# wq, wk and wv stored as one contiguous stretch for each load

**Profiler page.** The page is one execution under the profiler, slowest core; times in us unless marked ns, Lnnn a source line. Parts: engine busy times, 40 slices in busy tenths (PEclk is TensorE's granted clock), DMA queues, the critical chain, the costliest instruction groups (busy, mean ns, idle before and its releaser), DMA issues.

```text
span 114.8 us, 3106 instructions
## 1 busy us (share of the span) xinstructions
PE 109.6 (95%) x854; PEld 106.0 (92%) x854; DVE 87.6 (76%) x349; ACT 86.0 (75%) x349; POOL 65.5 (57%) x106
## 2 busy tenths in 40 slices
PE   6996999999999989999999999999999999999991
PEld 6894999899998989999999999999999999989980
DVE  1019888569889697797979797977979786979973
ACT  4006925997948979898989789898989888997330
POOL 2005735855362965775676578657756766259341
PEclk9999999999999999999999999999999999999999
DMA  3999999960000200031005000400310050013034
GB/s 102 271 276 412 427 389 409 410 248 3 0 6 0 91 0 3 6 128 55 0 0 183 0 0 16 166 0 0 139 44 0 0 183 3 0 60 123 0 137 137
DMA packets 6391, 12.70 MB, mean 111 GB/s; under 512 B 624, under 2 KB 3184, under 8 KB 6256
## 3 DMA queue, kind: packets, MB, share of 16 engines
q1 hardware_dynamic: 6096, 12.36, 29.5%
q10 hardware_dynamic: 288, 0.26, 0.7%
HBM read 8.42 MB, written 2.10 MB: 92 GB/s over the span
## 4 chain that ended last, share of the span: by engine, by line
PE 76%; DVE 7%; ACT 6%; DMA 5%; issue 2%; SPq 1%; POOL 1%; ACTq 0%; DVEq 0%
PE o_ps L416 8%; PE o_ps L418 7%; PE o_ps L417 7%; PE s_ps L416 7%; PE s_ps L417 7%; PE s_ps L418 7%; PE g_ps L476 6%; DMA wqt_sb<-in_wq_p 5%; PE f_ps L506 4%; ACT probs L690 4%; PE g_ps L489 3%; PE f_ps L416 2%; PE g_ps L430 2%; PE s_ps L602 1%; DVE wq_mean L1056 1%
## 5 line engine op out<-in xcount | busy, mean ns | idle before, releaser
L690 ACT ACTIVATE probs<-s_ps,neg_max,rstd 128x77 f32<-128x77 f32 x112 | 45.4, 428 | 4.0 <-DVE neg_max L927 3.9
L817 POOL TENSOR_TENSOR probs<-probs,recip 128x308 f32<-128x308 f32 x27 | 19.0, 703 | 23.4 <-DVE recip L933 23.4
L690 ACT ACTIVATION_READ_ACCUMULATOR probs<-s_ps,neg_max,rstd 128x1 f32 x112 | 24.3, 217 | 0.0
L416 PE MATMUL o_ps<-u_hi,pt_hi 128*128 128x256 f32 (+1 forms) x80 | 22.7, 284 | 0.2 <-DVE pt_lo L938 0.2
L418 PE MATMUL o_ps<-u_lo,pt_hi 128*128 128x256 f32 (+1 forms) x80 | 22.4, 280 | 0.0
L417 PE MATMUL o_ps<-u_hi,pt_lo 128*128 128x256 f32 (+1 forms) x80 | 22.3, 279 | 0.0
L416 PE MATMUL s_ps<-a_hi,xt_hi 128*128 128x308 f32 x64 | 22.1, 345 | 0.0
L418 PE MATMUL s_ps<-a_lo,xt_hi 128*128 128x308 f32 x64 | 19.4, 303 | 0.0
L417 PE MATMUL s_ps<-a_hi,xt_lo 128*128 128x308 f32 x64 | 19.4, 303 | 0.0
L416 PEld LDWEIGHTS o_ps<-u_hi,pt_hi 128*128 128x128 f32 (+1 forms) x80 | 15.0, 188 | 0.6 <-DVE pt_lo L938 0.6
L417 PEld LDWEIGHTS o_ps<-u_hi,pt_lo 128*128 128x128 f32 (+1 forms) x80 | 15.1, 189 | 0.0
(11 more groups left out here) (190 smaller groups left out, 271.3 us busy)
## 6 DMA issues: line engine op xcount, KB each, us to landing
xt_sb<-in_xt_p SPq DMA_DIRECT2D x4, 512.0 KB, 12.0
x_sb<-in_x_p SPq DMA_DIRECT2D x4, 512.0 KB, 13.0
x_sb<-x_tr SPq DMA_DIRECT2D x7, 256.0 KB, 2.4
out<-y_sb SPq DMA_DIRECT2D x6, 256.0 KB, 2.3
wqt_sb<-in_wq_p SPq DMA_DIRECT2D x4, 256.0 KB, 6.4
wo_sb<-in_wo_p SPq DMA_DIRECT2D x1, 1024.0 KB, 10.5
wk_sb<-in_wk_p SPq DMA_DIRECT2D x1, 512.0 KB, 4.0
wv_sb<-in_wv_p SPq DMA_DIRECT2D x1, 512.0 KB, 8.6
```

The lines of the kernel that those rows point to most:

```text
L416: pe.matmul(out_ap, hi, rhs_hi, start=first, stop=False)
L690: e = act.activation(probs_of(t)[:, par, h * TK:(h + 1) * TK], s_ps[:, 2 * par + half, (h - half * H // 2) * TK:(h - half * H // 2 + 1) * TK],
L817: pool.tensor_tensor(rows, rows, recip[:, par, hs].unsqueeze(2).broadcast_to([P, H // 2, TK]), ALU.mult).then_inc(probs_ready, 1)
```

**Timings so far.**

| what | before |
|---|---|
| median of 3 runs | 116.62 us (116.12 to 116.72) |
| span of the profiled execution | 114.8 us |
| TensorE busy | 109.6 us (95%) |
| VectorE, ScalarE, GpSimd busy | 87.6, 86.0, 65.5 us |
| q1, the queue of all loads and stores | 6096 packets, 12.36 MB |
| DMA wqt_sb in the chain that ended last | 5% |

**Computes.**

```python
x = x + xattn(layernorm(x), ctx_768, Wq, Wk, Wv, Wo, bo)
x = x + ffn(layernorm(x), Ws1, Ws2, W1, W2, Wr)
# xattn: q = x @ Wq, k = context @ Wk, v = context @ Wv  (8 heads of 128)
#        softmax(q k^T) v, then @ Wo + bo
# ffn:   relu(x @ Ws1)^2 @ Ws2 + sum_e trunc(prob_e) * (relu(x @ W1_e)^2 @ W2_e)
```

**Change tried.** Only the arrays in device memory and the sources of the loads change. wk and wv are each passed as two arrays, the main blocks and the tail blocks, and wq as an array whose first axis is the pair of heads that one load takes. Destinations in SBUF, sizes of the loads (512, 256 and 4 x 256 KB), their order and their semaphores stay. For one partition the source of a wk main load is still 4 KB in one piece, that of a tail and of a wq piece 2 KB; the distance from one partition's piece to the next was 6, 6 and 8 KB and is now 4, 2 and 2 KB.

```diff
--- before.py
+++ after.py
@@ -41,12 +41,12 @@
     return not isinstance(t, int) or 0 <= t < tiles
 
 
-def program(nc, x_p, xt_p, ctx_p, wq_p, wk_p, wv_p, wo_p, bo, wsr_p, ws2, w1, w2, out):
+def program(nc, x_p, xt_p, ctx_p, wq_p, wk_main, wk_tail, wv_main, wv_tail, wo_p, bo, wsr_p, ws2, w1, w2, out):
     B, TQ, D = out.shape
     TK = ctx_p.shape[2] // B
     H = wo_p.shape[1]
     HG = H // 2
-    WT = wk_p.shape[1]
+    WT = wk_main.shape[1] + wk_tail.shape[1]
     E, _, FE = w1.shape
     DCH = D // P
     BK = B * TK
@@ -318,9 +318,9 @@
 
         @block.sync
         def _(sp):
-            def load_context_weights(w_sb, w_p, main_in, tail_in):
-                sp.dma_start(w_sb[:, 0:H, :], w_p[:, 0:H, :]).then_inc(main_in, 16)
-                sp.dma_start(w_sb[:, H:WT, :], w_p[:, H:WT, :]).then_inc(tail_in, 16)
+            def load_context_weights(w_sb, w_main, w_tail, main_in, tail_in):
+                sp.dma_start(w_sb[:, 0:H, :], w_main).then_inc(main_in, 16)
+                sp.dma_start(w_sb[:, H:WT, :], w_tail).then_inc(tail_in, 16)
 
             def load_x_t(i):
                 sp.dma_start(xt_sb[:, i * GB:(i + 1) * GB, :, :, :].rearrange("p k c b n -> p (k c b n)"),
@@ -330,13 +330,13 @@
                 sp.dma_start(x_sb[:, i * TG:(i + 1) * TG, :], x_p[:, i * TG:(i + 1) * TG, :]).then_inc(x_in[i], 16)
 
             sp.dma_start(ctx_sb[:, :, :], ctx_p).then_inc(ctx_in, 16)
-            load_context_weights(wk_sb, wk_p, wk_in, wk_tail_in)
+            load_context_weights(wk_sb, wk_main, wk_tail, wk_in, wk_tail_in)
             for i in range(4):
-                sp.dma_start(wqt_sb[:, 2 * i:2 * i + 2, :], wq_p[:, 2 * i:2 * i + 2, :]).then_inc(wq_in[i], 16)
+                sp.dma_start(wqt_sb[:, 2 * i:2 * i + 2, :], wq_p[i, :, :, :]).then_inc(wq_in[i], 16)
             load_x_t(0)
             load_x(0)
             sp.dma_start(wsr_sb[:, :, :], wsr_p).then_inc(wsr_in, 16)
-            load_context_weights(wv_sb, wv_p, wv_in, wv_tail_in)
+            load_context_weights(wv_sb, wv_main, wv_tail, wv_in, wv_tail_in)
             sp.dma_start(wo_sb[:, :, :], wo_p).then_inc(wo_in, 16)
             sp.dma_start(bo_sb[:, :], bo.rearrange("(a d) -> a d", a=1).broadcast_to([P, D])).then_inc(bo_in, 16)
             sp.dma_start(ws2_sb[:, :], ws2).then_inc(ws2_in, 16)
@@ -1223,7 +1223,11 @@
 
         halves = w.reshape(w.shape[0], 2, -1, P)
         tail = halves[P:].reshape(P // 2, 2, 2, 2, P).transpose(2, 0, 1, 3, 4).reshape(P, 4, P)
-        return np.concatenate([w[:P].reshape(P, -1, P), tail], axis=1)
+        return w[:P].reshape(P, -1, P), tail
+
+    def by_head_pair(w):
+
+        return by_partition(w).reshape(P, 4, 2, -1).transpose(1, 0, 2, 3)
 
     def by_partition(w):
 
@@ -1240,8 +1244,9 @@
         "x_p": x.reshape(x.shape[0], -1, P, x.shape[-1]).transpose(2, 1, 0, 3).reshape(P, -1, x.shape[-1]),
         "xt_p": turned_rows(x),
         "ctx_p": context_rows(context.reshape(-1, context.shape[-1]).T),
-        "wq_p": by_partition(np.asarray(L0_xattn_Wq).T),
-        "wk_p": weight_rows(np.asarray(L0_xattn_Wk)), "wv_p": weight_rows(np.asarray(L0_xattn_Wv)),
+        "wq_p": by_head_pair(np.asarray(L0_xattn_Wq).T),
+        **dict(zip(("wk_main", "wk_tail"), weight_rows(np.asarray(L0_xattn_Wk)))),
+        **dict(zip(("wv_main", "wv_tail"), weight_rows(np.asarray(L0_xattn_Wv)))),
         "wo_p": by_partition(L0_xattn_Wo), "bo": L0_xattn_bo,
         "wsr_p": by_partition(np.concatenate([np.asarray(L0_ffn_Ws1), np.asarray(L0_ffn_Wr)], axis=1)),
         "ws2": L0_ffn_Ws2, "w1": L0_ffn_W1, "w2": L0_ffn_W2,
```

**Outcome.** The kernel now needs 0.71% less time.

The kernel is faster: 115.50 us median (20 runs, 115.09 to 116.57) against 116.43 us for the kernel before (20 runs). The ratio is 0.9929, 95% interval 0.9909 to 0.9950, that is 0.8 us. The spans of the two profiled executions differ by more, 114.8 and 113.3 us: a profile is one execution, and that of the kernel after is the fastest of its twenty (115.09 us).

What follows compares the result with a forecast made beforehand. TensorE is busy nearly throughout, so only the prologue, bound by the first wq piece, could change. A gain of a few tenths at most gave 116.4 us, between 115.6 without the hole and 117.5 if slower; range 115.3 to 117.0.

Steps and rivals of the forecast that it cites:

- the place: Prologue, the only part the change can act on: first wq piece is the binding load, landing 6.11 us after issue.
- the likeliest case: Prologue: the hole stays under the new layout, a few tenths at most, 116.4 us; within 0.5% had chance 0.46.
- the case that the distance made the hole: First wq piece: 0.8 us rather than some 1.8, wq chain 1.0 us earlier, end at 115.6 us; faster, chance 0.37.
- the hole: Low DMA rate around the first wq piece: 135 and 174 GB/s from 5 to 7 us, 326 before, 404 after.
- the start: First microseconds of the kernel: single lagging engines or first accesses make the hole, which stays under the new layout.
- An earlier wk: Prologue: wk products start at 5.36 us straight behind the warm-up, so wk landing earlier gains next to nothing.
- The slower side: wq loads: close pieces make sixteen engines read the same part of memory at once; slower by over 0.5%, chance 0.17.
- The slower case: One further wq piece at the hole's rate, 0.26 MB at 174 instead of 404 GB/s: 0.9 us more, 117.5 us.

**Why the prediction was right about the place and wrong about the likeliest case.**

**The main cause.** The first of the four wq loads was slow because its 2 KB pieces lay 8 KB apart in device memory and it was the first to read those rows. Its packets took 184 ns in the mean instead of 84 to 95, and the DMA engines moved 135 and 174 GB/s from 5 to 7 us while 0.81 to 0.83 of their time counted as busy. The change takes away the distance, the first piece lands 4.1 us after its issue instead of 6.1, and the kernel takes 115.50 us instead of 116.43 (ratio 0.9929). That the distance and not the lack of contiguity does it is shown by padding alone: with wq in the old order and its rows stretched from 8 to 10 KB the kernel took 115.74 us, ratio 0.9925.

**What was right.** The time of 115.5 us lies in the range of 115.3 to 117.0. The place was right too: the wq load bound the prologue, and what is won there reaches the end, since TensorE follows nearly without idle time (first scores at 13.38 us instead of 14.76, and from there 99.9 us to the end instead of 100.0). The sum for the case that the distance made the hole, 0.26 MB at 326 GB/s instead of at the hole's rate, gave 115.6 us, a tenth from the measured median. That it came so close is in part luck: it let the wq chain start 1.0 us earlier and the end move by as much. In the profiled executions the first wq piece landed 2.0 us earlier and the first scores came 1.4 us earlier; the median moved by 0.9 us.

**The step that failed.** The likeliest case was put at no change to speak of, 116.4 us, and faster at 0.37, because the later wq pieces have the same distance and run at up to 404 GB/s; so the hole was laid to the start. The observation holds (95, 85 and 85 ns a packet), the conclusion doesn't: the later pieces read other parts of rows that the first piece has already gone over. With a copy of wq for each load, the later three took 168, 244 and 184 ns a packet and the kernel 118.21 us; with four copies in 10 KB rows it was 84 to 90 ns for those three and 115.44 us. The later pieces of the kernel before were no test of the distance, as they differed from the first in a second respect.

**A second miss, smaller.** An earlier wk was said to gain next to nothing, since the wk products started straight behind the warm-up products. The reason does not hold. In all seven profiled executions TensorE begins to load the first weights of the wk products 0.10 to 0.11 us after wk has landed, while the last warm-up product starts anywhere from 4.5 to 4.9 us; wk lands at 5.23 us and the products start at 5.36 us before, at 4.82 and 4.96 us after. So wk's landing and not the warm-up sets them, though after the change the modelled end of the warm-up products, 5.01 us, falls on the same moment. After the change the chain runs through the wk products. The first wq piece came 2.0 us earlier and the first scores only 1.4 us, because this second path takes over. What an earlier wk is worth is not resolved: with wk and wv alone stored as one stretch for each load the ratio was 0.9980 (0.9956 to 1.0005), and with wq padded and wk left as it was the whole gain was there (0.9925). wk also landed 3.7 to 4.25 us after its issue in the five profiled executions with its old layout and 3.6 and 3.8 us in the two with the new one, so that the 3.6 us after the change are not shown to come from the layout. With wq alone stored as one stretch for each load the ratio was 0.9951 (0.9924 to 0.9978).

**The slower side.** Nothing came of the fear that pieces close together would crowd the sixteen DMA engines: with contiguous pieces the wq packets took 84 to 95 ns and the engines moved 342 and 397 GB/s from 5 to 7 us. The slower case was worked out at 117.5 us, which the range up to 117.0 us did not take in.

**What stays open.** The runs show that 8 KB is bad and 10 KB and 2 KB are good on a first read, not what in the memory makes it so, nor how little padding would do. In the runs with four copies, the distance between the copies changed with that between the rows (1 MB and 1.25 MB), so for the later loads the two are not told apart; for the first load, the padding of a single copy does that. Where the arrays lie in device memory is not on record. Page "DMA: Bandwidth & Descriptors" of the Trainium skill, section "Latency and other measured facts", reports loss of rate for copies between tensors in device memory, in pieces of 16 KiB, whose rows lie a large power of two apart (164 GB/s at 2 MiB and 103 at 4 MiB), cured by a few KiB of padding (214 GB/s) or by laying tiles out contiguously. Both cures work here, at a distance far below those (115.74 and 115.50 us). The same section of the Trainium skill says that the loss was independent of how many tiles were touched; here it mattered whether the rows had been read before, as the pieces after the first were not slow unless they read rows of their own.

**What to carry to other kernels.**

A DMA that is busy but moves less than half of its usual GB/s is worth a look at the distance between its partitions' pieces in device memory, and padding the rows is a one-line test of it. Before a second load is taken as evidence about a first, it has to differ in one thing only: here it shared the distance but read rows that had been read before. When the load that binds is sped up, the next one on the path (here wk) says how much of the gain is kept. And a profile is one execution: with wq alone stored as one stretch for each load it caught the slowest of twelve, 0.75 us of it by the clock, and its chain alone would have put the shortfall down to wk's layout.

**What the runs showed of the hardware.**

- With 2 KB pieces 8 KB apart, the first read of the rows took 132 to 184 ns a packet in the mean for the first piece (three profiled executions), and up to 718 ns for a single packet in the kernel before, where the median is 84 ns. Later reads of other parts of the same rows took 95, 85 and 85 ns, and 107, 86 and 84 ns with wk and wv alone stored as one stretch for each load.
- The slow packets did not all vanish. The first quarter of turned x, in 4 KB pieces 16 KB apart, had 8 of 128 packets over 199 ns before, and 32 after (usual time 159 ns; 22 with wk and wv alone changed, 60 with wq alone changed or in 10 KB rows, 45 with four copies in 10 KB rows, none with four copies in 8 KB rows). It still landed earlier, 6.1 us after issue instead of 7.4, and is not on the chain. Why it is hit when it comes earlier was not tried. wk's main load, in 4 KB pieces, had 29 such packets before, with pieces 6 KB apart, and 32 after, with pieces end to end (216 ns in the mean in both): pieces that lie together are no cure by themselves at the start of the kernel.
- In the profiled execution with wq alone stored as one stretch for each load, the 16 wk products took 3.08 us and 359 ns each in the mean, in the kernel before 2.33 us and 299 ns. The first ones start 0.26 us apart and, from 7.2 us on, 0.13 us; the record of the granted clock begins at 7.13 us there and at 5.09 us before. So the lower of TensorE's two clock levels cost 0.75 us in this execution. Before it rose, TensorE had run the warm-up products from 1.06 us on, waited 0.3 us for wk and run the first wk products. Why it rose so much later than in the other executions is open.
